# Feed-forward of a soft mixture of experts: stages of whole experts instead of half experts, in shared PSUM banks

### Which function is being tuned?

```python
def _L0_ffn_ref(x, phi, w1, b1, w2, b2):
    logits = jnp.einsum('bnd,esd->bnes', x, phi)          # 4 experts, 256 slots each
    B, N, E, S = logits.shape
    dispatch = jax.nn.softmax(logits, axis=1)
    combine = jax.nn.softmax(logits.reshape(B, N, E * S), axis=-1).reshape(B, N, E, S)
    slots = jnp.einsum('bnd,bnes->besd', x, dispatch)
    h = jax.nn.gelu(jnp.einsum('besd,edh->besh', slots, w1) + b1[None, :, None, :])
    y = jnp.einsum('besh,ehd->besd', h, w2) + b2[None, :, None, :]
    out = jnp.einsum('besd,bnes->bnd', y, combine)
    return out
...
h = _layernorm(h + _L0_ffn_ref(h, ...), axis=-1)
```

### Which lines change?

A stage is now a whole expert, and a pair has 4. The first product of an expert goes out as 512 columns in banks 0 to 3 and 256 columns in banks 4 and 5, with Gelu in three instructions of 1,024 columns. Banks 0 to 5 are then used by the other products once Gelu has read them. The two halves of the product back ("z") stand side by side in banks 6 and 7, at the end of the stage, ahead of the next expert's first product. The second weights of an expert follow two stages later, also in bank 7, and each expert's result is added on VectorE into `acc` instead of in PSUM. HF doubles in size to hold two whole experts, and raw weights are allocated with the attention's tensors.

```diff
@@ class FeedForwardWeights @@
-        self.PH = sb("PH", [P, SCH, 2 * P])
-        self.FB = sb("FB", [P, EXPERTS * HID])
-        self.RAW = sb("RAW", [P, EXPERTS, HID])
+        self.PH = sb("PH", [P, SCH, 2 * P], F32, raw)
+        self.FB = sb("FB", [P, EXPERTS * HID], F32, raw)
+        self.RAW = sb("RAW", [P, EXPERTS, HID], F32, raw)
...
 HH = HID // 2
+WIDE = 512
 STAGES = 2 * EXPERTS
-ROTATING = 2
 JOBS = ("y", "l", "t", "w", "cd", "zt")
-IN_TURN = ("l", "t", "w", "cd", "zt")
 
 
 def pair_items():
 
-    items = [(item, at - STAGES) for item, at in (
-        (("y", 0), 0.5), (("y", 1), 1.5), (("l", 0), 2.5), (("l", 1), 3.5),
-        (("t", 0), 3.55), (("t", 1), 4.65), (("expt",), 5.25), (("expc",), 5.26), (("dt",), 6.15))]
-    for s in range(STAGES):
-        items += [(("h", s), s), (("z", s), s + 1.1), (("ze", s), s + 1.1), (("w", s), s - 1.8),
-                  (("w2", s), s + 2.3), (("zt", s), s + 1.4)]
-    items += [(("cd", e), 2 * e - (1.4 if e else 0.85)) for e in range(EXPERTS)]
-    return items + [(("sum", 0), 6.97), (("sum", 1), 7.97), (("sum", 2), STAGES + 0.95),
-                    (("out",), STAGES + 1.97), (("norm",), STAGES + 2.97)]
-
-
-ORDER = ("h", "z", "ze", "w", "w2", "out", "zt", "y", "l", "cd", "t", "expt", "expc", "dt", "sum", "norm")
+    items = [(item, at - EXPERTS) for item, at in (
+        (("y", 0), 0.31), (("y", 1), 0.42), (("l", 0), 1.31), (("l", 1), 1.55),
+        (("t", 0), 2.31), (("t", 1), 2.47), (("expt",), 2.51), (("expc",), 2.52), (("dt",), 3.05))]
+    for e in range(EXPERTS):
+        items += [(("h", e), e), (("cd", e), e - 0.5), (("w2", e), e + 2.1), (("add", e), e + 2.2)]
+        for n in range(2):
+            s = 2 * e + n
+            items += [(("z", s), e + 0.9 + 0.03 * n), (("ze", s), e + 0.9 + 0.03 * n), (("w", s), e - 0.7 + 0.05 * n),
+                      (("zt", s), e + 1.4 + 0.05 * n)]
+    return items + [(("sum", 0), 3.6), (("sum", 1), 3.97), (("sum", 2), 4.47), (("out",), 5.25), (("norm",), 5.6)]
+
+
+ORDER = ("h", "add", "z", "ze", "w", "w2", "out", "zt", "y", "l", "cd", "t", "expt", "expc", "dt", "sum", "norm")
+
+
+def bank_of(ev):
+
+    kind, i = ev
+    return {"w": i % 2, "zt": 2 + i % 2, "cd": 4, "y": 5 - 5 * i, "l": 5, "t": 5}[kind]
+
+
+READ_BY = (1, 1, 2, 2, 3, 3)
...
 
-    def bank(self, r, ev):
-
-        return (self.turn + turns_of(self.pairs).index((r, ev))) % ROTATING
+    def earlier(self, r, ev):
+
+        at = self.events.index((r, ev))
+        return [x for x in self.events[:at] if x[1][0] in JOBS]
+
+    def evicted(self, r, ev):
+
+        return self.job(len(self.earlier(r, ev)))
+
+    def period(self, r, ev):
+
+        at = self.events.index((r, ev))
+        return [x[1][1] for x in self.events[:at + 1] if x[1][0] == "h"][-1] if 0 in self.pairs else None
+
+    def given_up(self, r, ev):
+
+        b, at = bank_of(ev), self.events.index((r, ev))
+        if 0 in self.pairs:
+            return self.times(0, 3 * EXPERTS, 3 * self.period(r, ev) + READ_BY[b])
+        return self.times(-1, 3 * EXPERTS, 3 * EXPERTS) if -1 in self.pairs else None
 
     def free(self, r, ev):
 
-        turns = turns_of(self.pairs)
-        n = turns.index((r, ev))
-        if n >= ROTATING:
-            return self.job(self.jobs[turns[n - ROTATING]] + 1)
-        before = list(self.before)
-        if not before:
-            return None
-        earlier = [i for i, x in enumerate(before) if x[1][0] in IN_TURN][n - ROTATING]
-        return self.job(earlier + 1 - len(before))
+        at = self.events.index((r, ev))
+        for x in reversed(self.events[:at]):
+            if x[1][0] == "h":
+                break
+            if x[1][0] in JOBS and bank_of(x[1]) == bank_of(ev):
+                return self.job(self.jobs[x] + 1)
+        return None
 
...
-        HF = sb("HF", [P, 4, 2, HH])
+        HF = sb("HF", [P, 2, 2, 2, HID])
...
-        HB, ZB, OB, MB = 0, 4, 5, 6
-
-        def bank(g, r, ev):
-            return ps[:, MB + g.bank(r, ev), :] if ev[0] in IN_TURN else ps[:, ZB, HH:512]
+        ZB, OB = 6, 7
...
-        LINKS, OLINKS, O_READ, CS_READ = 5, 10, 8, 7
+        LINKS, OLINKS, CS_READ = 5, 13, 3
+        ADDED = (1, 2, 8, 11)
...
-                        b = bank(g, r, ev)
-                        if kind in IN_TURN:
-                            wait(pe, m_cp, g.free(r, ev))
+                        b = ps[:, bank_of(ev), :]
+                        wait(pe, h_act, g.given_up(r, ev))
+                        wait(pe, m_cp, g.free(r, ev))
                     if kind == "h":
-                        e, cols = i // 2, slice(HH * (i % 2), HH * (i % 2) + HH)
-                        wait(pe, m_cp, g.ready(r, ("w", i), ("cd", e)))
-                        wait(pe, h_act, g.times(r, 2 * STAGES, 2 * i))
-                        for c in range(2):
+                        wait(pe, m_cp, g.ready(r, ("w", 2 * i + 1), ("cd", i)))
+                        wait(pe, h_act, g.times(r, 3 * EXPERTS, 3 * i))
+
+                        def hidden(to, c, cols):
                             for n, (pd, pr) in enumerate(((0, 0), (0, 1), (1, 0))):
                                 for img in range(2):
-                                    ins = mm(ps[:, HB + 2 * c + img, 0:HH], D[IMG[img], e % 2, pd, P * c:P * c + P],
-                                             R[IMG[img], e % 2, pr, cols], start=(n == 0), stop=(n == 2))
-                            ins.then_inc(h_mm, 1)
+                                    ins = mm(to[img], D[IMG[img], i % 2, pd, P * c:P * c + P], R[IMG[img], i % 2, pr, cols],
+                                             start=(n == 0), stop=(n == 2))
+                            return ins
+
+                        for c in range(2):
+                            hidden((ps[:, 2 * c, :], ps[:, 2 * c + 1, :]), c, slice(0, WIDE)).then_inc(h_mm, 1)
+                        wait(pe, m_cp, g.evicted(r, ev))
+                        for c in range(2):
+                            lo = 256 * c
+                            ins = hidden((ps[:, 4, lo:lo + 256], ps[:, 5, lo:lo + 256]), c, slice(WIDE, HID))
+                        ins.then_inc(h_mm, 1)
                     if kind == "z":
-                        wait(pe, h_act, g.times(r, 2 * STAGES, 2 * i + 2))
-                        wait(pe, z_cp, g.times(r, STAGES, i))
-                        if i < 2:
-                            wait(pe, m_cp, g.ready(r + 1, ("y", i)))
+                        e, cols = i // 2, slice(HH * (i % 2), HH * (i % 2) + HH)
+                        wait(pe, h_act, g.times(r, 3 * EXPERTS, 3 * e + 3))
+                        wait(pe, z_cp, g.times(r, STAGES, i - 1))
+                        if i % 2:
+                            wait(pe, olink, g.times(r, OLINKS, ADDED[e - 2]) if e > 1 else g.times(r - 1, OLINKS, ADDED[e + 2]))
                         for c in range(2):
                             for img in range(2):
-                                ins = mm(ps[IMG[img], ZB, 0:HH], CT[:, i // 2 % 2, c, IMG[img]], HF[:, 2 * (i % 2) + c, img, :],
+                                ins = mm(ps[IMG[img], ZB + i % 2, 0:HH], CT[:, e % 2, c, IMG[img]], HF[:, e % 2, c, img, cols],
                                          start=(c == 0), stop=(c == 1))
                         ins.then_inc(z_mm, 1)
                     if kind == "zt":
@@ -1679,19 +1698,15 @@
                         for x in range(3):
                             ins = nc.tensor.transpose(b[:, P * x:P * x + P], ZS[:, i % 2, P * x:P * x + P], ident[:, :])
                     if kind == "w2":
-                        wait(pe, m_cp, g.ready(r, ("zt", i)))
-                        if i == 0:
-                            if g.fixed:
-                                pe.wait_ge(fw.last_in, 16 * 2)
-                            wait(pe, olink, g.times(r - 1, OLINKS, O_READ))
-                        for x in range(3):
-                            ins = mm(ps[:, OB, 0:E], ZT[:, i % 2, x, :], W2[:, 3 * i + x, :],
-                                     start=(i + x == 0), stop=(i == STAGES - 1 and x == 2))
+                        wait(pe, m_cp, g.ready(r, ("zt", 2 * i + 1)))
+                        wait(pe, z_cp, g.times(r, STAGES, 2 * i + 2 + 2 * (g.pairs != (-1,) or i < EXPERTS - 1)))
+                        if i == 0 and g.fixed:
+                            pe.wait_ge(fw.last_in, 16 * 2)
+                        for x in range(6):
+                            ins = mm(ps[:, OB, 0:E], ZT[:, x // 3, x % 3, :], W2[:, 6 * i + x, :], start=(x == 0), stop=(x == 5))
                         ins.then_inc(w_mm, 1)
                     if kind == "y":
                         wait(pe, yp, g.times(r, 1, 1))
-                        if i:
-                            wait(pe, m_cp, g.ready(r, ("y", 0)))
                         ins = nc.tensor.transpose(b[:, 0:P], YP[:, s, P * i:P * i + P], ident[:, :])
...
                     if kind == "h":
```

(57 more changed lines are left out.)

### What does the profiler show before the change?

One profiled execution on the slowest core, in us unless ns is written; L12 is line 12 of the kernel. 1 busy time (PEld: TensorE's weight loads), 2 busy tenths in 40 slices (PEclk: granted clock), 3 DMA queues, 4 the chain that ended last, 5 costly groups with the idle time before them and its releaser, 6 DMA issues.

```text
span 2397.8 us, 53994 instructions
## 1 busy us (share of the span) xinstructions
PE 2311.5 (96%) x20538; PEld 1586.1 (66%) x20538; DVE 1257.7 (52%) x3141; ACT 1176.5 (49%) x1729; POOL 162.6 (7%) x276
## 2 busy tenths in 40 slices
PE   7999999999998969999999999999999999999998
PEld 4555555555554757777777777777777777777776
DVE  6434343343432655555555555555555555555554
ACT  3545454555654624454445445444544544454443
POOL 2000000000000440000000000000000000000000
PEclk9999999999999979999999999999999999999999
DMA  8988998889873100000000000000000000000000
GB/s 92 151 120 127 126 126 126 122 122 132 128 119 104 28 0 1 4 2 1 3 1 1 1 3 1 1 3 1 1 1 3 1 1 1 3 1 1 3 1 3
DMA packets 58744, 100.02 MB, mean 42 GB/s; under 512 B 36968, under 2 KB 44730, under 8 KB 58619
## 3 DMA queue, kind: packets, MB, share of 16 engines
q1 hardware_dynamic: 58216, 98.18, 27.9%
q10 hardware_dynamic: 405, 0.06, 0.0%
HBM read 18.55 MB, written 2.41 MB: 9 GB/s over the span
## 4 chain that ended last, share of the span: by engine, by line
PE 53%; ACT 6%; issue 2%; DVE 1%; ACTq 0%; POOL 0%; POOLq 0%; DVEq 0%
PE psf L1674 14%; PE psf L1664 12%; PE psf L1707 10%; PE psf L1688 8%; PE psf L1699 4%; PE psf L1680 3%; ACT L1751 2%; ACT L1746 2%; ACT C L1743 1%; PE psf L1704 1%; PE psf L1713 1%; ACT HF L1751 1%; PE psf L1716 1%; DVE ZT L1829 1%; ACT LT L1746 0%
## 5 line engine op out<-in xcount | busy, mean ns | idle before, releaser
L1751 ACT ACTIVATE HF<-psf 128x768 f32<-128x768 f32 x512 | 387.1, 808 | 258.9 <-PE psf L1664 258.5
L1674 PE MATMUL psf<-HF,CT 128*64 128x384 f32 x2048 | 386.9, 499 | 0.3 <-DVE YT L1799 0.3
L1664 PE MATMUL psf<-R,FD 64*128 64x384 f32 x3072 | 339.1, 352 | 7.5 <-ACT HF L1751 7.5
L1707 PEld LDWEIGHTS psf<-FW,YT 128*128 128x128 f32 (+1 forms) x1280 | 212.5, 189 | 135.1 <-issue 133.1
L621 DVE SCALAR_TENSOR_TENSOR GQ<-ps,TQB,GQ 128x512 f32<-128x512 f32 x147 | 101.5, 745 | 374.0 <-PE ps L757 374.0
L1707 PE MATMUL psf<-FW,YT 128*128 128x384 f32 (+1 forms) x1280 | 294.9, 360 | 1.8 <-DVE LT L1815 1.8
L1688 PE MATMUL psf<-FW,ZT 128*128 128x192 f32 x1536 | 291.9, 325 | 0.7 <-DVE ZT L1829 0.7
L1664 PEld LDWEIGHTS psf<-R,FD 64*128 64x128 f32 x3072 | 256.6, 185 | 52.8 <-issue 37.2
L1737 ACT ACTIVATE R<-psf 128x384 fp32r<-128x384 f32 x256 | 125.7, 491 | 297.3 <-PE psf L1707 297.3
L1826 DVE COPY ZS<-psf 128x384 f32<-128x384 f32 x256 | 142.6, 557 | 238.2 <-PE psf L1674 236.9
L1790 DVE TENSOR_TENSOR R<-psf,R 128x384 fp32r<-128x384 f32 x256 | 142.6, 557 | 237.6 <-ACT R L1737 234.9
(11 more groups left out here) (251 smaller groups left out, 2724.0 us busy)
## 6 DMA issues: line engine op xcount, KB each, us to landing
GQ<-G SPq DMA_DIRECT2D x196, 192.0 KB, 5.2
DQ<-D SPq DMA_DIRECT2D x100, 192.0 KB, 7.3
DQ<-Y SPq DMA_DIRECT2D x96, 192.0 KB, 7.6
X<-in_x SPq DMA_DIRECT2D x42, 224.0 KB, 7.9
out_tokens<-fo SPq DMA_DIRECT2D x64, 36.8 KB
FW<-in_fw SPq DMA_DIRECT2D x1, 2304.0 KB, 11.4
RAW<-in_fw SPq DMA_DIRECT2D x4, 384.0 KB, 5.0
RAW<-in_fw SPq DMA_DIRECT2D x8, 192.0 KB, 3.7
```

Of the source, the lines that this page charges most:

```text
L1664: ins = mm(ps[:, HB + 2 * c + img, 0:HH], D[IMG[img], e % 2, pd, P * c:P * c + P], R[IMG[img], e % 2, pr, cols], start=(n == 0), stop=(n = ...
L1674: ins = mm(ps[IMG[img], ZB, 0:HH], CT[:, i // 2 % 2, c, IMG[img]], HF[:, 2 * (i % 2) + c, img, :], start=(c == 0), stop=(c == 1))
L1707: ins = mm(b[:, 0:HH], YT[0:rows, s, py, :], W1[0:rows, pw, HH * i:HH * i + HH], start=(n == 0), stop=(n == 4))
L1751: act.activation(HF[:, 2 * (i % 2) + c, :, :], ps[:, HB + 2 * c:HB + 2 * c + 2, 0:HH], ACT.Gelu_apprx_tanh).then_inc(h_act, 1)
```

### How long did it take before?

| | |
|---|---|
| median of 3 runs | 2404.12 us (2399.8 to 2408.28) |
| profiled execution, its own time | 2399.79 us |
| its span | 2397.8 us |
| PE busy | 2311.5 us (96%) |
| PEld (weight loads) busy | 1586.1 us (66%) |
| DVE busy | 1257.7 us (52%) |
| ACT busy | 1176.5 us (49%) |
| granted TensorE clock, mean | 0.981 |

### Did it help?

The edit saved 3.3% of the run time.

The changed kernel takes 2323.13 us (median of 4 runs, 2320.15 to 2328.21) against 2403.25 us for the kernel before: a ratio of 0.967 (95% interval 0.964 to 0.969), 80 us less. The profiled execution spans 2326.3 us, against 2397.8.

What follows compares the result with a forecast made beforehand. The prediction took TensorE to bound feed-forward. Savings of 31 us (product back and weights), 4 (logits), 12 (exponentials) and 5 to 15 (first product) made about 60 us less: 2,342 us, range 2,305 to 2,378.

Steps and rivals of the forecast that it cites:

- each kind of product entered half as often: Feed-forward on TensorE: whole experts enter the first product, product back and weights product once instead of twice, saving non-streaming time.
- TensorE alone bounds feed-forward: Feed-forward: TensorE is busy 99.27 of 100 us, so only its own time counts; ScalarE and VectorE have room.
- Product back, 0.13 us an entry, 17 us: Product back to tokens: 0.13 of its 1.44 us is not streaming; with the weights product, 31 us saved over 128 experts.
- First product, a gain of 5 to 15 us: First product: one entry less gives 27 us, exposed loads under 256 columns lose 19; a gain near 5 to 15 taken.
- The price of 0.104 us a load: First product's narrow part: weight loads possibly not hidden under 256 columns, 1.25 us for twelve.
- Weights product, 0.11 us an entry, 14 us: Weights product: about 0.11 us is not streaming, from comparing 0.98 us at 384 columns with the logits product's 1.27 at 512.
- Logits product beside a weights product, 4 us: Logits product placed next to a weights product: about 0.1 us saved a pair, 4 us in all.
- Exponentials move under the product back, 12 us: Exponentials with two table loads, delaying the first product some 0.4 us a pair, move under the longer product back: 12 us.
- New waits small: Feed-forward: three Gelus near 1.05 us each end before the product back; a shared bank is first refilled after second weights.

### Why was the prediction right: fewer changes of shape, in a sum whose parts were off?

The main cause: TensorE changes the shape of its array less often. Per half expert it used to go from full-size matmuls to the first product, which works on halves of the rows, to the product back, which works on halves of the columns, and back to full size. Whole experts do that once instead of twice, 3 changes instead of 6 for each of 128 experts. Two spare transposes per expert, put between the parts of these two products so that they added 4 changes, made the kernel 92 us slower than the same two transposes put beside others (2430.91 against 2338.89 us). 82 us of it is in the groups at the changes, 0.16 us a change, and 8 us a wait for a bank that the control had hidden. At that price the 384 changes saved are 62 us of the measured 80. Read straight from the kernels before and after, a round of three changes costs 0.20 us in the first product, 0.15 in the product back and 0.09 in the full-size group ahead. Over 128 experts that is 26 + 19 + 12 = 57 us.

The Trainium skill's page TensorEngine Tiling (Array Packing), Key Properties, says that changing the tiling mode drains the engine. The trace agrees in so far as each change costs time, and in that the weight load at a change starts together with its matmul, where the load of the same transpose beside others starts 0.17 us ahead. Whether the time is a drain or the load that is then not hidden, no run here separates.

The time was forecast as 2,342 us, 62 less than before, and came out as 2323.13, 80 less. The direction was right, and so was the mechanism (each kind of product entered half as often) for the two products that change the shape. For the weights product and the logits product, which are full size like the transposes, an entry cost 0.03 us at most (3.8 us over 128). The steps, each with what was measured over all of feed-forward:

- **TensorE alone bounds feed-forward.** Right. It was 99.27% busy before and 98.86% after, with the clock at full, and its time in feed-forward fell by 76.3 us.
- **Product back, 0.13 us an entry, 17 us.** Right: 2.73 us for two halves instead of 2.88, 19 us, of which 15.3 are left in the sum, since once a pair the first product behind it now starts 0.10 us late, when VectorE's copies are done (3 us).
- **First product, a gain of 5 to 15 us, said to be half way between 27 gained and 19 lost to exposed weight loads (half way is 4).** This step was mis-sized. It measured 25.9 us, the whole saving of one entry. The price of 0.104 us a load came from dividing 1.25 us by twelve loads, which charged the loads with the streaming that hides them and with the cost of the entry. The narrow part, for which the prediction had 1.25 us, took 0.91 in the kernels that entered it apart from the wide one, its own entry included. With the first product in 36 loads of 256 columns instead of 24 wider ones, an expert took 2.35 us instead of 2.29, and the kernel 2327.88 us.
- **Weights product, 0.11 us an entry, 14 us.** Wrong term: 3.8 us. The 0.11 was what a line through two groups of different width left over, and not a cost of entry: in the kernel before, the weights product took 0.99 us in the median behind the product back and 0.97 behind a transpose. With three transposes put between the two halves of the weights product, all together took 2.19 us, against 1.90 plus 0.33 side by side: a change of data type alone is free.
- **Logits product beside a weights product, 4 us.** It was there for one of two a pair (1.17 us instead of 1.27, 3 us). The other now stands ahead of the product back and pays for that change of shape (1.35 us instead of 1.27, 2 us), and the first pair's takes 2 us more. The sum is 1.5 us more.
- **Exponentials move under the product back, 12 us.** The stall did go, about 10 us (97 times transposes ahead of the first product took 0.42 us in the median, but 50.5 us in the sum, 9.8 over 97 x 0.42). The forecast compared 0.73 us with 0.35, a group that the first product does not follow. But the second transpose of the logits now waits for its shared bank, 0.52 us a pair (1.18 us for six transposes instead of 0.66), 16 us, where it waited 0.29 us (9 us) before. The net is 3 us.
- **Left out: the group ahead of a change pays as well.** Before, each group of transposes ran about 0.09 us longer when the first product followed (0.42 instead of 0.33, 256 times, 23 us). Now the first product follows the product back directly, and only the product back has a full-size group in front: 96 times transposes (0.31 us instead of 0.22) and 31 times the logits product, 11 us in all. The net is 12 us. It is part of the 29.0 us that all transposes together take less; the rest is the exponentials' stall and small differences.
- **New waits small.** Right in size: the profile names 0.36 us a pair after (0.52 by the starts, as above). But the freedom was thin. With the second half's transpose put late, the first product waited 0.28 us an expert for a bank to be emptied.

That the sum came near is partly luck: three terms that were too high (weights product, logits product and exponentials) stood against two that were too low or missing (first product, transposes). Of the 76 us in feed-forward, 57 are the changes of shape. The other 19 were isolated by no run: the net of waits, 4 us each at the weights product and the second weights, and transposes that follow each other a little faster (0.22 us instead of 0.26 for two, 5 us).

### What carries over to other kernels?

Count the changes of array shape on a TensorE that is never idle: the busy share does not show them, only the distance from the start of one group to that of the next does. Group products of one shape (both halves, both widths) even at the price of more PSUM banks and longer delays. By the same count, a full-size product between one of row halves and one of column halves would make two changes of one; no run here tried that order. When an experiment adds such a change, use a spare instruction that no other engine waits for, beside a control. Two moves of real work, a transpose between the halves of the product back and the second weights between the parts of the first product, mixed 38 and 54 us of what was asked with waits of 47 and 19 us.

### What did the runs show of the hardware that was not expected?

- To leave a product for full-size work and come back to it costs 0.30 us for the product back and 0.35 to 0.43 for the first product: 0.15 to 0.20 us in the product, and 0.15 in the work between if it is transposes, 0.23 if it is the second weights. Transposes that have a change only behind them take 0.09 us longer.
- A change between fp32 and fp32r in one shape costs nothing (2.19 against 2.23 us).
- In 64*128 halves, 36 matmuls of 256 columns with a load each take 2.35 us, almost what 24 of 512 and 256 columns take (2.29 us): 0.06 us for twelve loads more.
